# One rate row in place of 128, a mean from ScalarE's sums, and one reordered subtraction in a four-layer block

**Trace summary.** How to read it: one execution, slowest core, us unless ns; L and a number is a source line. 1 busy time by engine, 2 the same in 40 slices (tenths; PEclk the granted TensorE clock), 3 DMA queues, 4 the chain that set the end, 5 groups by cost and what they waited for, 6 DMA issues and landing times.

```text
span 55.1 us, 1018 instructions; the slowest of 8 cores (53.8 to 55.1 us)
## 1 busy us (share of the span) xinstructions
PE 46.7 (85%) x321; PEld 40.6 (74%) x322; DVE 44.2 (80%) x127; ACT 38.8 (71%) x75; POOL 27.0 (49%) x56
## 2 busy tenths in 40 slices
PE   2999899999999999999782649999998578999910
PEld 2999789999799898899652431999996356777700
DVE  3037899778999998938779899999999969999430
ACT  1719568947914899998906999889998798658000
POOL 4704893545889985731979570034019990000000
PEclk9999999999999999999997555555599999999999
DMA  0697899999999998999999999885200000000002
GB/s 0 157 204 120 254 296 267 273 347 339 312 315 368 372 290 280 297 335 364 304 359 291 345 351 351 315 321 220 113 36 0 0 0 0 0 0 0 0 0 95
DMA packets 3273, 11.42 MB, mean 207 GB/s; under 512 B 508, under 2 KB 1196, under 8 KB 2628
## 3 DMA queue, kind: packets, MB, share of 16 engines
q1 hardware_dynamic: 2980, 11.18, 63.7%
q10 hardware_dynamic: 288, 0.19, 1.2%
HBM read 11.23 MB, written 0.13 MB: 206 GB/s over the span
## 4 chain that ended last, share of the span: by engine, by line
DVE 27%; DMA 20%; ACT 16%; SPq 11%; PE 9%; issue 8%; POOL 3%
DMA raw<-in_l_w 20%; SPq L298 5%; ACT w_abs_out L486 3%; DVE wg L716 3%; PE ps L1130 3%; PE ps L1182 3%; DVE hid L879 3%; DVE hid L884 3%; DVE act L931 2%; DVE z_t L864 2%; ACT L573 2%; ACT L568 2%; DVE st L696 2%; POOL raw L372 2%; ACT w21q L478 2%
## 5 line engine op out<-in xcount | busy, mean ns | idle before, releaser
L958 PE MATMUL ps<-ones 128*128 128x128 f32 x64 | 11.5, 342 | 2.2 <-ACT t_tok L583 1.2
L958 PEld LDWEIGHTS ps<-ones 128*128 128x128 f32 x64 | 10.4, 247 | 2.7 <-ACT t_tok L583 1.4
L372 POOL TENSOR_SCALAR raw<-raw,w_inv 128x1024 f32<-128x1024 f32 (+1 forms) x5 | 5.2, 1034 | 7.6 <-DVE w_inv L680 4.3
L652 DVE TENSOR_TENSOR_SCAN back<-row,ps 128x255 f32<-128x255 f32 x12 | 7.5, 664 | 0.2 <-ACT row L530 0.2
L1003 PE MATMUL ps<-y,up_w 128*128 128x128 f32 x52 | 6.8, 282 | 0.0
L1003 PEld LDWEIGHTS ps<-y,up_w 128*128 128x128 f32 x52 | 6.1, 192 | 0.2
L1022 PE MATMUL ps<-dn_w,h 128*128 128x256 f32 x26 | 6.0, 382 | 0.0
L648 DVE TENSOR_TENSOR_SCAN mix<-ps,row 128x128 f32<-128x128 f32 x16 | 5.9, 405 | 0.0
L486 ACT ACTIVATE w_abs_out<-raw 128x1024 bf16<-128x1024 f32 (+2 forms) x4 | 4.6, 1156 | 0.9 <-DMA raw<-in_l_w 0.9
L1022 PEld LDWEIGHTS ps<-dn_w,h 128*128 128x128 f32 x26 | 4.8, 190 | 0.6
L994 PE MATMUL ps<-mix,wide 128*128 128x128 f32 x12 | 3.5, 384 | 0.0
(11 more groups left out here) (187 smaller groups left out, 116.8 us busy)
## 6 DMA issues: line engine op xcount, KB each, us to landing
gate_raw<-in_w_gate SPq DMA_DIRECT2D x2, 1024.0 KB, 24.3
raw<-in_l_w SPq DMA_DIRECT2D x2, 512.0 KB, 14.4
raw<-in_l_w SPq DMA_DIRECT2D x1, 1024.0 KB, 17.4
rows<-in_rows_in SPq DMA_DIRECT2D x1, 1024.0 KB, 21.1
lin_raw<-in_w_lin SPq DMA_DIRECT2D x1, 1024.0 KB, 26.7
up_w<-in_w_up SPq DMA_DIRECT2D x1, 688.0 KB, 7.8
dn_w<-in_w_dn SPq DMA_DIRECT2D x1, 640.0 KB, 10.5
up_w<-in_w_up SPq DMA_DIRECT2D x1, 512.0 KB, 9.0
```

The lines of the kernel that those rows point to most:

```text
L372: nc.gpsimd.tensor_scalar(raw[i][:, part], raw[i][:, part], w_inv[:, i:i + 1], ROUND, ALU.mult, ALU.add).then_inc(w_round, 1)
L652: return nc.vector.tensor_tensor_scan(back[:, BACK_OF[l], c, k, 0:T - 1][:, ::-1], row[:, c, k, 1:T][:, ::-1], decay(l, c, T - 1), 0.0, AL ...
L958: nc.tensor.matmul(ps[:, bank, 0:P], ones[:], ones[:], start=True, stop=True)
```

**Starting point.**

- time, median of 3 runs: 56.81 us (56.74 to 56.97)
- the profiled execution: 56.9 us, span of its slowest core 55.1 us (others from 53.8)
- busy share of the span: PE 85%, PEld 74%, DVE 80%, ACT 71%, POOL 49%
- chain that ended last: DVE 27%, DMA 20%, ACT 16%, SPq 11%, PE 9%, issue 8%, POOL 3%
- granted TensorE clock, mean: 0.907 on that core; halved in the slices from 37 to 46 us
- DMA: 11.42 MB, mean 207 GB/s

**Computes.**

```python
def cond(r, k, v, w, u, time_emb):          # called with r = x, k = v = side; T = C = 256
    tf = sigmoid(sum(time_emb, -1))
    decay = exp(-exp(w)) * (0.5 + 0.5 * tf)
    ek = exp(minimum(k, 30)); ekv = ek * v
    # a = a * decay + ekv ; b = b * decay + ek, along the tokens, forward (nf, df) and backward (nb, db)
    euk = exp(minimum(u + k, 30))
    base = sigmoid(r) * (nf + nb - ekv + euk * v) / maximum(df + db - ek + euk, 1e-8)
    return base * (0.8 + 0.2 * tf)

x = x + L0_ffn(cond0(x))      # shared expert and 8 routed experts, top 2
x = x + L1_ffn(cond1(x))      # rms norm, int8 activations, ternary weights
x = x + L2_ffn(cond2(x))      # below
x = x + L3_ffn(cond3(x))      # gelu(y Wg) * (y Wf), then W_lin, in fp8

def L2_ffn(x, w1, b1, ln_g, ln_b, w2, b2):
    h = silu(bitlinear158(x, w1, b1))       # 256 -> 1024, ternary weights, quantised activations
    h = gelu(h)
    mu = mean(h); var = mean((h - mu) ** 2)
    h = (h - mu) * rsqrt(var + 1e-5) * ln_g + ln_b
    return bitlinear158(h, w2, b2)          # 1024 -> 256
```

**Change tried.**

1. The row `w` of layer 3 comes as one partition of 256 values with the 128 negative ages behind it. ScalarE takes its exponential, TensorE multiplies it by the ages into a 128x256 PSUM tile, ScalarE takes the exponential of that and, apart from it, of the capped `k`, and GpSimd multiplies the two. The load of `late` shrinks from 257.5 KB to 128 KB, a load of 1.5 KB is added behind `x_ch` on ScalarE's queue, and the ages ride in `x_ch`. GpSimd's first work is now the cap of that row. ScalarE's exponential between layer 0 and layer 1 goes, as do two warm matmuls.
2. Layer 2's mean comes from sums that ScalarE's two gelu instructions accumulate. The variance is put together from one statistics pass over the first half and one Square pass of ScalarE over the second half around the first half's mean; GpSimd does the small arithmetic and the power -0.5. The second ternary weight is cut at 768 of 2048 columns instead of 1024.
3. In the tail VectorE makes `narrow(0)` ahead of `gate_product(1)`.

```diff
@@ gpsimd, first work
+            pool.wait_ge(ld_rates, 16)
+            nc.gpsimd.tensor_scalar(rates[:, 0:C], rates[:, 0:C], W_LIMIT, LOWEST, ALU.min, ALU.max).then_inc(rates_cap, 1)
             row_kv(0, k_own[:])
             cap_rest()
             cap_bonus(0)
@@ gpsimd, late rows
-            pool.wait_ge(ld_late, 16)
+            pool.wait_ge(ld_x, 16)
             link(nc.gpsimd.tensor_tensor(late_dec[:, 1:2], late_dec[:, 0:1], age, ALU.pow))
             nc.gpsimd.tensor_tensor(late_dec[:, 2:3], late_dec[:, 1:2], not_first, ALU.mult).then_inc(late_decs, 1)
-            nc.gpsimd.tensor_scalar(late_cap[:], late_k, LIMIT, LOWEST, ALU.min, ALU.max)
-            pool.wait_ge(late_rates, 1)
-            link(nc.gpsimd.tensor_scalar(late_arg[:], late_arg[:], minus_age, 0.0, ALU.mult, ALU.add))
-            nc.gpsimd.tensor_tensor(late_arg[:], late_arg[:], late_cap[:], ALU.add).then_inc(late_args, 1)
+            pool.wait_ge(ld_late, 16)
+            nc.gpsimd.tensor_scalar(late_cap[:], late_k[:], LIMIT, LOWEST, ALU.min, ALU.max).then_inc(late_capped, 1)
+            pool.wait_ge(late_powers, 1)
+            pool.wait_ge(late_exp, 1)
+            nc.gpsimd.tensor_tensor(late_row[:, 0], late_pow[:], late_cap[:], ALU.mult).then_inc(late_den, 1)
@@ gpsimd, layer 2
-            ternary(2, slice(0, HID))
+            ternary(2, slice(0, FIRST_ROUND))
+            pool.wait_ge(h_mid, 1)
+            nc.gpsimd.tensor_scalar(h_base, bn2[:, 1:2], 0.5, L2_EPS, ALU.mult, ALU.add)
+            link(nc.gpsimd.tensor_tensor(h_off, h_mean, bn2[:, 0:1], ALU.subtract))
+            link(nc.gpsimd.tensor_scalar(h_spread, h_off, h_off, h_base, ALU.mult, ALU.subtract))
+            pool.wait_ge(h_second, 1)
+            link(nc.gpsimd.tensor_scalar(h_base, h_add, 1.0 / HID, h_spread, ALU.mult, ALU.subtract))
+            nc.gpsimd.tensor_tensor(h_rstd, h_base, half[:, 1:2], ALU.pow).then_inc(h_std, 1)
             pool.wait_ge(h_norm, 2)
-            ternary(2, slice(HID, 2 * HID))
+            ternary(2, slice(FIRST_ROUND, 2 * HID))
@@ scalar
             nc.scalar.dma_start(x_ch[:], x_in).then_inc(ld_x, 16)
+            nc.scalar.dma_start(rates[:], rates_in).then_inc(ld_rates, 16)
...
             bonus_of(0)
+            act_e.wait_ge(rates_cap, 1)
+            nc.scalar.activation(rates[:, 0:C], rates[:, 0:C], ACT.Exp).then_inc(rates_exp, 1)
             act_e.wait_ge(k_min_r, 1)
...
-            act_e.wait_ge(ld_late, 16)
-            nc.scalar.activation(late_arg[:], late_rate, ACT.Exp).then_inc(late_rates, 1)
+            nc.scalar.activation(late_pow[:], late_ps, ACT.Exp).then_inc(late_powers, 1)
+            act_e.wait_ge(late_capped, 1)
+            nc.scalar.activation(late_cap[:], late_cap[:], ACT.Exp).then_inc(late_exp, 1)
             tables_of(SILU)
...
             recip(mix[:, 1:3, :, 0], mix[:, 1:3, :, 0])
-            act_e.wait_ge(late_args, 1)
-            nc.scalar.activation(late_row[:, 0], late_arg[:], ACT.Exp).then_inc(late_den, 1)
             tables_of(GELU)
@@ scalar, layer 2
                 nc.scalar.activation(hid[:, n * HALF:(n + 1) * HALF], z_t[:, n * HALF:(n + 1) * HALF], ACT.Gelu,
-                                     scale=0.5).then_inc(h_gelu, 1)
+                                     scale=0.5, accum_out=(h_sum0, h_sum1)[n]).then_inc(h_gelu, 1)
+            act_e.wait_ge(h_var, 1)
+            act_e.wait_ge(h_gelu, 2)
+            nc.scalar.activation(hid_sq[:, 0:HALF], hid[:, HALF:HID], ACT.Square, scale=-1.0, bias=bn2[:, 0:1],
+                                 accum_out=h_add).then_inc(h_second, 1)
             tables_of(LN_EXP)
-            act_e.wait_ge(h_var, 1)
-            link(nc.scalar.activation(ln[:, 0:1], bn2[:, 1:2], ACT.Ln, bias=half[:, 4:5]))
-            nc.scalar.activation(ln[:, 1:2], ln[:, 0:1], ACT.Exp, scale=-0.5).then_inc(h_std, 1)
             act_e.wait_ge(den3_sum, 1)
             recip(mix[:, 3, :, 0], den3_ps)
-            ternary_out(2, 4, slice(0, HID))
+            ternary_out(2, 4, slice(0, FIRST_ROUND))
...
-            ternary_out(2, 5, slice(HID, 2 * HID))
+            ternary_out(2, 5, slice(FIRST_ROUND, 2 * HID))
@@ vector, layer 2
+            dve.wait_ge(h_gelu, 1)
+            link(nc.vector.bn_stats(bn6[:], half_of(hid, 0)))
+            nc.vector.bn_aggr(bn2[:], bn6[:]).then_inc(h_var, 1)
+            dve.wait_ge(h_gelu, 2)
+            nc.vector.tensor_scalar(h_mean, h_sum0, h_sum1, 1.0 / HID, ALU.add, ALU.mult).then_inc(h_mid, 1)
+            dve.wait_ge(h_mid, 1)
+            dve.wait_ge(ld_ln, 16)
+
             for n in range(2):
-                dve.wait_ge(h_gelu, n + 1)
-                stats = sent(nc.vector.bn_stats(bn6[:, n], half_of(hid, n)))
-            after(stats)
-            nc.vector.bn_aggr(bn2[:], bn6[:].rearrange("p n s -> p (n s)")).then_inc(h_var, 1)
-            dve.wait_ge(h_var, 1)
-            dve.wait_ge(ld_ln, 16)
-
-            for n in range(2):
-                centred = sent(nc.vector.scalar_tensor_tensor(half_of(hid, n), half_of(hid, n), bn2[:, 0:1],
+                if n:
+                    dve.wait_ge(h_second, 1)
+                centred = sent(nc.vector.scalar_tensor_tensor(half_of(hid, n), half_of(hid, n), h_mean,
                                                               half_of(ln_g, n), ALU.subtract, ALU.mult))
@@ vector, tail
-            product = sent(gate_product(1))
             narrow(0)
-            after(product)
+            link(gate_product(1))
             widen(1)
@@ tensor
-            for signal, value, count in ((ones_set, 1, 9), (decays, 1, 2)):
-                pe.wait_ge(signal, value)
-                warm(count)
+            pe.wait_ge(ones_set, 1)
+            warm(9)
...
+            pe.wait_ge(rates_exp, 1)
+            nc.tensor.matmul(late_ps, rates[:, C:], rates[:, 0:C], start=True, stop=True)
             pe.wait_ge(bonus_cap, 1)
```

More of the change, by code:

```diff
@@ L56 @@
 BACK_OF = (0, 1, 0, 2)
+FIRST_ROUND = 3 * C
 WU = 2 * LAYERS * CH
@@ L68 @@
 LIMIT = 30.0
+W_LIMIT = 60.0
 FLOOR = 1e-8
@@ L90, in bank_tiles, with build @@
     return range(b * PER_BANK, min(ROUTED, (b + 1) * PER_BANK))
-def build(nc, heads_in, k_own_in, k_rest_in, x_in, late_in, w_up, w_dn, w_dn_short, pick, l1_w, l2_w1, l2_w2, vec_in, rows_in,
+def build(nc, heads_in, k_own_in, k_rest_in, x_in, rates_in, late_in, w_up, w_dn, w_dn_short, pick, l1_w, l2_w1, l2_w2, vec_in, rows_in,
           w_gate, w_lin, out):
@@ L108, in build @@
         k_rest = sb("k_rest", [P, CH, REST])
-        x_ch = sb("x_ch", [P, CH * (TOK + EXPERTS)])
+        x_ch = sb("x_ch", [P, CH * (TOK + EXPERTS) + 2])
         xT = x_ch[:, 0:CH * TOK]
-        router = x_ch[:, CH * TOK:].rearrange("p (c e) -> p c e", c=CH)
+        age, not_first = (x_ch[:, CH * (TOK + EXPERTS) + i:CH * (TOK + EXPERTS) + i + 1] for i in range(2))
+        router = x_ch[:, CH * TOK:CH * (TOK + EXPERTS)].rearrange("p (c e) -> p c e", c=CH)
         wide = sb("wide", [P, 2 * CH - 1, P])
@@ L129, in build @@
         lin_raw = sb("lin_raw", [P, HC, C])
[L132 to L135, removed]
+        late_k = sb("late_k", [P, C])
+        rates = sb("rates", [1, C + P])
+        late_pow = sb("late_pow", [P, C])
         late_cap = sb("late_cap", [P, C])
@@ L186, in build @@
         hid_t = sb("hid_t", [P, HC, TOK], BF16)
-        bn6, bn2 = sb("bn6", [P, 2, 6]), sb("bn2", [P, 2])
-        ln = sb("ln", [P, 4])
+        bn6, bn2 = sb("bn6", [P, 6]), sb("bn2", [P, 2])
+        ln = sb("ln", [P, 8])
+        h_mean, h_rstd, h_sum0, h_sum1, h_off, h_base, h_spread, h_add = (ln[:, i:i + 1] for i in range(8))
         wg8 = sb("wg8", [P, 2 * CH, HID], F8)
@@ L211, in build @@
         total_ps = [ps[:, b, at:at + 1] for b, at in ((5, 500), (5, 501), (5, 502))]
+        late_ps = ps[:, 7, C:2 * C]
         carry_ps = ps[:, 5, 504:504 + 2 * CH]
@@ L239, in build @@
         ld_w1b = sem("ld_w1b")
-        ld_late, late_rates, late_args, late_den, late_num, late_decs, carried = (
-            sem(n) for n in ("ld_late", "late_rates", "late_args", "late_den", "late_num", "late_decs", "carried"))
+        ld_late, ld_rates, rates_cap, rates_exp, late_powers, late_capped, late_exp, late_den, late_num, late_decs, carried = (
+            sem(n) for n in ("ld_late", "ld_rates", "rates_cap", "rates_exp", "late_powers", "late_capped", "late_exp",
+                             "late_den", "late_num", "late_decs", "carried"))
         ld_w = [sem(f"ld_w{i}") for i in range(3)]
@@ L266, in build @@
         y_quant, y_turned, y_copied, out_done = sem("y_quant"), sem("y_turned"), sem("y_copied"), sem("out_done")
-        z_done, z_ready, z_tanh, z_silu, h_gelu, h_var, h_std, h_norm, h_sq, h_quant, h_turned = (
-            sem(n) for n in ("z_done", "z_ready", "z_tanh", "z_silu", "h_gelu", "h_var", "h_std", "h_norm", "h_sq",
+        z_done, z_ready, z_tanh, z_silu, h_gelu, h_var, h_mid, h_second, h_std, h_norm, h_sq, h_quant, h_turned = (
```

(24 more changed lines are left out.)

**Predicted.** It took the chain of waits to run through ScalarE between layers 0 and 1 and VectorE in layer 2. A later layer 1 (+0.4 us) and layer 2's gain (-0.2 us) made +0.2 us: 57.0 us, range 56.3 to 57.6 us.

**Outcome.** Change in run time: +8.9%.

| | before | after |
|---|---|---|
| time, median | 56.82 us (10 runs, 56.5 to 57.39) | 62.19 us (10 runs, 61.49 to 64.34) |
| ratio | | 1.0886, 95% interval 1.0821 to 1.0951 |
| profiled execution | 56.9 us, span 55.1 us on core 6 | 61.85 us, span 60.0 us on core 3 |
| spans of the eight cores | 53.8 to 55.1 us | 56.2 to 60.0 us |

The change costs 5.4 us. In the trace before, the granted clock is halved from 30 to 40 us (0.51 in that stretch), and not from 37 to 46 us as the table before says.

A forecast was written before the change was run, and what follows sets the result against it.

The forecast's parts named there:

- layer 0's scans and its TensorE work start 1.2 to 1.3 us later: Opening: rate row expected at about 5.8 us, GpSimd's first product at 6.2 us, 1.3 us later, and layer 0 behind it.
- worst case: Strongest way to slower: the rate row lands at 6.3 us or later, layer 1 starts 0.9 us late, 57.5 us.
- The slack of 0.9 us: Ahead of layer 1: gamma turn's last matmuls ended at 24.40 us, the gated product using them started at 25.25 us.
- The gain of 0.4 us from ScalarE's missing exponential: Just ahead of layer 1's tanh: a 0.40 us exponential goes, weights land sooner; 0.4 us or more, swallowed by the delay.
- 0.2 us of gain: Layer 2: the first copy back, at 43.69 us before, starts near 43.5 us.
- ScalarE's table load: Layer 2: it moves behind the Square pass, 0.9 us later, so ScalarE is not ready sooner though VectorE is.
- the 0.45 us forecast: Layer 2: VectorE is ready about 0.45 us sooner.
- The tail: forecast nothing: End of the kernel: the tail stays, as the sooner subtraction delays the second product as much.

**Why the prediction was wrong.**

The forecast was 57.0 us, no change, within 56.3 to 57.6 us. It took 62.19 us, 8.9% more.

**The main cause.** GpSimd's first work now waits for a row that is loaded last on ScalarE's queue, and layer 0's start hangs on it. On the slowest core of the changed kernel GpSimd's first product started at 6.84 us instead of 4.97 us on the same core before, 1.9 us late. TensorE, without work for 1.17 and 0.82 us meanwhile, then computed layer 0's sums at half rate: a pair of weight loads took 0.55 us instead of 0.30 us, and the stretch from that product to layer 0's last gated product took 7.20 us instead of 5.08 us. Together that gated product started 4.0 us late. With the row's steps alone moved behind layer 0's work the kernel took 59.61 us (58.33 us in the execution where no core lagged); with layer 2 put back and the two warm matmuls back as well, 57.3 us. With the wait kept, but TensorE filled through it and the two warm matmuls back, it took 60.89 us. There the core with the latest row took 5.08 us for that stretch, so the half rate went and the wait of 1.9 us stayed. The trace prices the half rate at 2.1 us on the slowest core. The times price it less well. Between the medians it is 1.3 us (62.19 less 60.89), with the filling's own cost in it, and 0.9 us of that came with the two warm matmuls alone (61.33 us). The intervals of the ratios touch: 1.0821 to 1.0951 for the changed kernel, 1.0662 to 1.0821 for the filled one.

**The step that failed: "layer 0's scans and its TensorE work start 1.2 to 1.3 us later".** The prediction named the wait and sized it at 1.3 us; it was 1.9 us on the slowest core (the row expected at 5.8 us, found at 6.37 us there and from 3.9 to 6.6 us over the cores). Its worst case was this one, a row at 6.3 us or later, and it gave layer 1 a delay of 0.9 us for it and 57.5 us in all. Layer 1's first tanh started 4.1 us late on that core (27.99 us instead of 23.87 us). The step took the delay to be a shift. It was a shift and a slower engine: nothing in the prediction priced what TensorE does when its work comes late, nor the two warm matmuls that went. In the changed kernel TensorE's first pairs take 0.46 us each (0.93 us for two) on the core with the late row and on the one with the early row alike, and the second rises while it is kept busy. The Trainium skill says in "TensorE: Matmul & The Clock Gate", section "What's actually happening", that the default state is throttled and that activity releases it. The trace agrees: 0.55 us for a pair on the core that idled and 0.30 us on the one that had risen, and on a third core a granted clock of 0.50, the 1.2 GHz level, for 3.3 us after a stretch in which TensorE was busy for 2.15 of 2.80 us.

**The two warm matmuls.** Taken out of the kernel before, and nothing else, they cost nothing by the median (56.58 us against 56.53 us). With the row's steps behind layer 0's work, executions without them had a lagging core in six of eight, and the one kernel with them in none of four. With the wait kept, putting them back took the median from 62.19 to 61.33 us, and on a core whose row came at 5.4 us in both kernels the stretch behind GpSimd's product from 6.72 to 5.07 us; where the row came at 6.6 us TensorE fell to half rate with them too. They make the rise surer where the wait is short, and aren't the cause of the 5.4 us. Why a core lags so much more often in the one program than in the other isn't settled.

**The slack of 0.9 us.** The prediction let a slack of 0.9 us ahead of layer 1 take up most of the delay. It was read from the slowest core of before, whose ScalarE had waited for the first weights. Measured, 0.48 us of the 4.05 us came back between layer 0 and layer 2's gelu, against that core; against the same core of before (25.10 us in that stretch, 25.26 us after) nothing came back. There layer 1's first tanh waits for TensorE's matmuls of layer 0 (0.19 us idle before it), so the slack of another path is of no use.

**The gain of 0.4 us from ScalarE's missing exponential.** It doesn't show. From layer 0's last gated product to layer 2's gelu the changed kernel is 0.2 us slower on the same core; TensorE and not ScalarE ends last there, ahead of the tanh. The kernel with the row's steps behind layer 0's work, the warm matmuls back and layer 2 as before is still 0.8 us over the one before. The traces put this 0.8 us down to the place that this run gave the row's matmul: inside TensorE's packed stretch it makes 24 matmuls last 3.67 us instead of 2.86 us. In its place in the changed kernel it costs nothing there, and the way from the gated product to the tanh is as short as before on four cores (13.79 us, 13.81 us at the least before) with the wait kept and the warm matmuls back. On three others it takes 14.37 us: GpSimd's new product starts 0.07 us ahead of a small addition of VectorE, which then takes 0.67 us instead of 0.17 us, and TensorE waits for it. The prediction had no term for this. No run moves that product alone.

**Layer 2: forecast 0.2 us of gain, measured 1.06 us of loss.** The prediction let ScalarE's table load set the end of this stretch and put the chain of GpSimd's small operations at nothing. VectorE was ready 0.58 us sooner, near the 0.45 us forecast, but the result wasn't. The trace before has a 128x1 addition on GpSimd at 0.19 us, but also a power of one at 0.56 us (25.95 us). The five operations took 0.62, 0.69, 0.39, 0.29 and 0.56 us, 2.9 us with the gaps between them, and VectorE waited 1.69 us for them. So VectorE, behind GpSimd, and not ScalarE's table load set the end of the stretch from the gelu to the first copy back, which grew from 7.96 to 9.13 us. The kernel before with layer 2 alone changed took 57.59 us, ratio 1.0204, with the same wait of 1.69 us.

**The tail: forecast nothing, measured 0.09 us.** From the first copy back to the last addition it takes 8.92 us with the new order and 8.83 us with the old one.

**What to carry to other kernels.**

A load's size says nothing of where its wait may stand: a small one that is issued late can land late (here 1.5 KB at 6.37 us, after 137 KB at 5.7 us), so its first consumer must not stand ahead of work that everything hangs on. When work reaches TensorE late in the opening, count the delay and a half rate behind it, and look at the slowest of all cores, as one that doesn't rise sets the time. Before small arithmetic moves to another engine, price it from an operation of that form that runs beside the same neighbours, and count the links between its steps. Look too at what the moved work starts beside: a new GpSimd operation can hold up a short VectorE one that TensorE waits for.

**What the runs showed of the hardware.**

- A load of 137 KB issued at 1.72 us instead of 1.20 us, then behind the first large weight load (issued at 1.63 us on another queue) instead of ahead of it, took 7.7 to 9.3 us to land, on all eight cores of two kernels, instead of 2.7 to 4.9 us in the nine other kernels. Half a microsecond of issue time went with four of landing. The load also stood behind the 1.5 KB row on its own queue then, and no run tells the two apart.
- The landing of one 1.5 KB row, the same program on eight cores, spread from 3.94 to 6.62 us; the slowest core sets the time.
- In the profile the granted clock reads 1.00 from the start, also where the pair of weight loads takes 0.55 us (core 3, 5 to 14 us, mean 1.00). Durations of one and the same form show the level there. On core 0 it reads 1.00 through the opening as well, where two pairs took 0.83 us, and falls to 0.50 only from 9.1 us on.
- A GpSimd subtraction of 128x1 took 0.69 us while VectorE ran two passes with two SBUF inputs (1.50 us together) and ended 0.06 us after them; an addition of the same size took 0.19 us later on. The Trainium skill, "GPSIMD Engine Reference", section "Key points", has the two engines share their SBUF interfaces, with contention when VectorE has two SBUF inputs. The trace agrees with it; a run that takes VectorE's passes away wasn't made.
- The other way round, a VectorE addition of 128x8 took 0.67 or 0.68 us on each core where a GpSimd product of 128x256 had started 0.06 or 0.07 us ahead of it, and ended within 0.03 us of that product; where the product started 0.05 or 0.06 us behind it, it took 0.17 us (cores 1, 5 and 7 against 0, 2, 4 and 6 of the kernel with the wait kept and the warm matmuls back).
